# Attention and ternary FFN on eight cores: in the first token block, VectorE's copies of the next xT go ahead of the rounding of w_down

## The chip, the cores and the metric

One Trainium2 chip, eight NeuronCores on two dies (cores 0 to 3 and 4 to 7). Each core takes two of the sixteen sequences and works alone; there is no exchange between cores. The time is the device time of the slowest core in microseconds. Of the kernel before, three runs gave a median of 427.17 us (426.35 to 427.36).

## The reference

For x of shape (16, 1024, 256), in float32:

```
xn = layernorm(x)
# attention, 16 heads of 16
ct_q = xn @ Wd_q + b;   q = heads(ct_q @ Wu_q + b) + heads(rope(ct_q @ Wq_r + b))
ct_kv = xn @ Wd_kv + b; k = heads(ct_kv @ Wu_k + b) + heads(rope(xn @ Wk_r + b))
v = heads(ct_kv @ Wu_v + b)
s = softmax(q k^T / sqrt(16 + 128 + 128)) v @ Wo + b
# gate: two ternary linear layers (256 -> 1024 -> 256) around a gelu
ternary_linear(x, w): alpha = mean|w|; w_t = sign(w) * (|w| > 0.5 alpha)
                      return (x / (rms(x) + 1e-8)) @ w_t^T
g = silu(ternary_linear(gelu(ternary_linear(xn, w_up)), w_down))
out = x + s * g
```

## The kernel before

A core's two sequences are 2048 tokens. The first part (`project`) goes over them in N = 4 blocks of 512 tokens, m = 0 to 3. In a block, n being the one after m:

- `transpose_xn(n)` (TensorE, L509) turns the normalised tokens, VectorE copies the result from PSUM to `xT` (`read_xT`, L939, two copies of 128x512), and TensorE makes the compressed `ct` for q and for k, v from it (`compress`, L525, `bank<-xT,pack`). ScalarE reads these (`read_ct`, L754).
- From `ct` and `xT` come q and k (`q_angles`, `k_angles`, then `q_rest`, `k_rest` on TensorE; `with_angles` L971 and `with_rest` L980 on VectorE; `rotate` L1150 on GpSimd). q and k are stored as an upper float16 half (`upper_heads`, ScalarE) and a lower one (`lower_heads`, GpSimd L1173: `low_q`, then `low_k`). `largest` (VectorE L987) takes the largest absolute value of q or k of a block into `qk_max`, which is read at the end of the program.
- The gate's hidden layer goes in eight slots f = 0 to 7: `up(m, f)` (TensorE, L525, `bank<-yT,wup_t`), gelu, square and a float16 copy (`hidden`, ScalarE L791 to L810), the lower half of the hidden value (`lower_hidden`, VectorE L950), the sum of squares (odd slots on VectorE L958, even slots on GpSimd L1143), and `down(m, f)` (TensorE, L589). The input of `up`, `yT`, is made from `y` and its two float16 parts; GpSimd makes the lower one (`lower_part`, L1134), and TensorE turns both (`transpose_y`, L519).

The weights w_up and w_down are rounded to -1, 0, 1 in the kernel, during block 0: ScalarE sums the absolute values, TensorE totals them, and VectorE makes the limits, a mask (`negative_weights`, L891) and then the rounded weights (`round_weights`, L897, 128x2048, from two float32 tensors in SBUF). The semaphore `ternary` counts mask and rounding: 2 after w_up, 4 after w_down. `down(0, 0)` waits for `ternary` 4.

The order on each engine is written out by hand: every engine has a queue in order of its program, and the pieces above stand in it as `first_slots(m)` (f = 0 to 3) and `second_slots(m)` (f = 4 to 7) say on TensorE and VectorE, and `slots(m)` on ScalarE and GpSimd. On VectorE block 0 has a branch of its own in `first_slots`, at whose end stand the values, the rounding of w_down, `largest(0, 0)`, the two copies of `xT` of block 1, and `lower_hidden(0, 3)`:

```
read_values(0, 1)
round_weights(1, "wdn")
largest(0, 0)
read_xT(1, 0)
read_xT(1, 1)
lower_hidden(0, 3)
```

On TensorE `transpose_xn(1)` ends `first_slots(0)`, and `second_slots(0)` begins with `up(0, 4)`, `compress(1, 0)`, `compress(1, 1)`, `down(0, 0)`, `up(0, 5)`. On GpSimd the two `lower_heads` are followed by `add_squares(0, 4)`, `lower_part(1)` and the factors of the layer norm of block 2. The second part (`attend`) is the attention proper, 8 groups of four heads, in which ScalarE's exponentials (L1655) and TensorE's products (L1525, L1567) run side by side.

Of the kernel before, what the change touches and what calls it, by code (L numbers as in the profile page):

```python
# [286 lines left out]
def project(nc, sem, sb, ctx, B, c, v_ones, gate, qk_max, shared, sc, sources, wup, wdn, x, halves_d, full_d):  # L287
# [24 lines left out]
    summed, totalled, limits, ternary = sem("abs_summed"), sem("abs_totalled"), sem("limits"), sem("ternary")  # L312
# [20 lines left out]
    def high(name, b, tokens):  # L333

        return sc.q_rows[:, b, :, tokens] if name == "q" else high_k[:]
# [73 lines left out]
    def region(*u):  # L409
        return bank[bank_of[u]][:]  # L410
# [13 lines left out]
    def tokens_of(n):  # L424
        return slice(n % HB * BT, (n % HB + 1) * BT)
# [437 lines left out]
    def _(dve):  # L863
        def statistics(n):

            if n:
                dve.wait_ge(x_loaded[n % 2], 16 * ((n + 1) // 2))
                dve.wait_ge(y_ready, n)
                dve.wait_ge(xn_ready, NT * n)
            for t in range(NT):  # L870
                if not n:
                    dve.wait_ge(first_x_loaded[t // (NT // 2)], 16)
                nc.vector.bn_stats(stats[:, t], x_s[:, n % 2, t]).then_inc(stat_done, 1)
            dve.wait_ge(stat_done, NT * n + NT)
            for t in range(NT):
                nc.vector.bn_aggr(mv[:, t], stats[:, t]).then_inc(mv_done, 1)

        def limits_of(i):

            at = slice(i, i + 1)  # L880
            dve.wait_ge(totalled, i + 1)
            nc.vector.tensor_scalar(limit[:, at], shared[:, at], 0.5 / (D * F), None, ALU.mult).then_inc(limits, 1)
            nc.vector.tensor_scalar(minus_limit[:, at], shared[:, at], -0.5 / (D * F), None, ALU.mult
                                    ).then_inc(limits, 1)

        def negative_weights(i, name):

            dve.wait_ge(limits, 2 * i + 2)
            if i:
                dve.wait_ge(ternary, 2)  # L890
            nc.vector.tensor_scalar(below, raw[name], minus_limit[:, i:i + 1], None, ALU.is_lt).then_inc(ternary, 1)  # L891

        def round_weights(i, name):

            dve.wait_ge(ternary, 2 * i + 1)
            flat = c[name][:].rearrange("p a b -> p (a b)")
            nc.vector.scalar_tensor_tensor(flat, raw[name], limit[:, i:i + 1], below, ALU.is_gt,  # L897
                                           ALU.subtract).then_inc(ternary, 1)
# [37 lines left out]
        def read_xT(n, k):  # L936

            dve.wait_ge(mm["xT"], 2 * n + k + 1)
            nc.vector.tensor_copy(xT[:, k], region("xT", n, k)).then_inc(rd["xT"], 1)  # L939

        def read_second_yT(n):

            dve.wait_ge(mm["yT"], 2 * n + 2)
            nc.vector.tensor_copy(yT[:, n % 2, 1].rearrange("p a t -> p (a t)"), region("yT1", n, 0).bitcast(F16)
                                  ).then_inc(rd["yT1"], 1)

        def lower_hidden(m, f):

            dve.wait_ge(hhi_ready, KF * m + f + 1)
            nc.vector.tensor_tensor(h_parts[:, 1, f], region("up", m, f), h_parts[:, 0, f], ALU.subtract  # L950
                                    ).then_inc(rd["up"], 1)
            if f > 1 and f % 2:
                k = ADDS * m + f // 2 - 1
                dve.wait_ge(sq_ready, KF * m + f + 1)
                if k:
                    dve.wait_ge(added[1], k)
                total = sq_sum[m % 2][:, 1]
                nc.vector.tensor_tensor(total, total, sq[:, 1, k % 2], ALU.add).then_inc(added[1], 1)  # L958

        def with_angles(n, i):  # L960

            name, e = "qk"[i // 2], i % 2
            bias, tokens = c[("bqr", "bkr")[i // 2]][:, e:e + 1], tokens_of(n)
            if n and e == 0:

                dve.wait_ge(stored["full"], 32 * n)
                dve.wait_ge(low_ready, 2 * n - 1 + i // 2)
                dve.wait_ge(qk_max_ready, 2 * n - 1 + i // 2)
            dve.wait_ge(mm["qk"], 8 * n + i + 1)
            ps = region("qk", n, i)  # L970
            nc.vector.scalar_tensor_tensor(rot[name][:, 2 * e:2 * e + 2], ps.unsqueeze(1).broadcast_to([P, 2, BT]), bias,  # L971
                                           c["angles"][:, :, tokens], ALU.add, ALU.mult).then_inc(rd["qk"], 1)

        def with_rest(n, i):

            name, e = "qk"[i // 2 - 2], i % 2
            bias = c[("buq", "buk")[i // 2 - 2]][:, e:e + 1]
            dve.wait_ge(mm["qk"], 8 * n + i + 1)
            dve.wait_ge(rope_ready, 4 * n + i - 3)
            nc.vector.scalar_tensor_tensor(full[name][:, e], region("qk", n, i), bias, rope[name][:, e],  # L980
                                           ALU.add, ALU.add).then_inc(rd["qk"], 1)

        def largest(n, j):

            name = "qk"[j]
            dve.wait_ge(rd["qk"], 8 * n + 6 + 2 * j)
            nc.vector.tensor_reduce(qk_max[:, 2 * n + j:2 * n + j + 1], full[name].rearrange("p e t -> p (e t)"),  # L987
                                    AX.X, ALU.max, apply_absolute_value=True).then_inc(qk_max_ready, 1)

        def read_values(n, i):  # L990

            dve.wait_ge(mm["v"], 2 * n + i + 1)
            for j in range(2):
                t = 2 * i + j
                ps = region("v", n, i)[:, j * D:(j + 1) * D]
                nc.vector.tensor_tensor(v_ones[:, n // HB, n % HB * NT + t, :, 0:HD],
                                        ps.rearrange("p (h c) -> p h c", c=HD),
                                        c["buv"].rearrange("p (h c) -> p h c", c=HD), ALU.add).then_inc(rd["v"], 1)

        def mean_square(m):  # L1000

            dve.wait_ge(mm["ss"], m + 1)
            nc.vector.tensor_scalar(ms["mean"][:], region("ss", m, 0)[:, 0:NT], 1.0 / F, None, ALU.mult
                                    ).then_inc(rd["ss"], 1)

        def first_slots(m):
            n = m + 1
            with_rest(m, 4)
            lower_hidden(m, 0)
            with_rest(m, 5)  # L1010

            with_rest(m, 6)
            lower_hidden(m, 1)
            if m:
                mean_square(m - 1)
            with_rest(m, 7)
            if m == 0:
                limits_of(1)
                negative_weights(1, "wdn")

            if m == 0:
                read_values(0, 0)
                lower_hidden(0, 2)
                read_values(0, 1)
                round_weights(1, "wdn")
                largest(0, 0)

                read_xT(1, 0)
                read_xT(1, 1)
                lower_hidden(0, 3)  # L1030
                return
            if n < N:
                read_xT(n, 0)
            lower_hidden(m, 2)
            if n < N:
                read_xT(n, 1)
            largest(m, 0)

            read_values(m, 0)
            lower_hidden(m, 3)  # L1040
            read_values(m, 1)

        def second_slots(m):
            n = m + 1
            lower_hidden(m, 4)
            if n + 1 < N:
                statistics(n + 1)

            with_angles(n, 0)
            lower_hidden(m, 5)  # L1050
            with_angles(n, 1)

            lower_hidden(m, 6)
            read_second_yT(n)
            largest(m, 1)

            with_angles(n, 2)
            lower_hidden(m, 7)
            with_angles(n, 3)
# [34 lines left out]
        for m in range(N):  # L1094
            first_slots(m)
            if m == 0:
                dve.wait_ge(loaded["angles_loaded1"], 16 * len(sources["angles_loaded1"]))
            if m + 1 < N:
                second_slots(m)
# [3 lines left out]
    def _(pool):  # L1103
# [62 lines left out]
        def lower_heads(n, j):  # L1166

            name = "qk"[j]
            pool.wait_ge(high_ready, 2 * n + j + 1)
            if n and name == "q":  # L1170

                pool.wait_ge(stored["low"], 32 * n)
            nc.gpsimd.tensor_tensor(low[name][:], full[name], high(name, n // HB, tokens_of(n)), ALU.subtract  # L1173
                                    ).then_inc(low_ready, 1)
# [724 lines left out]
```

## Time and profile before

| | |
|---|---|
| median of 3 runs | 427.17 us (426.35 to 427.36) |
| the profiled execution's own time | 428.0 us |
| its span, from the first to the last instruction, slowest core (core 0) | 426.2 us |
| spans of the eight cores | 422.0 to 426.2 us |
| first part, on core 0 | to about 157 us |
| attention, on core 0 | from 162.9 us |

The own time is the span and 1.8 us around it. Times in the views are from the first instruction of the core shown. In the timelines a row is one or several instructions in a row, with start, duration, engine, line, operation, output<-inputs, shape, how many, and in brackets how long the engine had been idle before and what ended that. Durations of matmuls are modelled to the end of the pipeline, so a row's end lies a little behind the start of the next.

### The profile page before, as it was taken

The page shows a single profiled execution, that of the slowest core. Times are in us where ns is not written, and L with a number is a line of the kernel's source. Part 1 is how long each engine was busy: PE and PEld are TensorE (multiplying, and loading weights), DVE is VectorE, ACT ScalarE, POOL GpSimd, SP SyncE. Part 2 cuts the span into 40 slices and gives each one's busy share as a digit, 9 for nine tenths or more (in the row PEclk, how much of TensorE's full clock was granted, in tenths as well). Part 3 has the DMA queues.
Part 4 walks back from the last instruction along what each step waited for, and adds up shares of the span by engine and source line. Part 5 has one row for each costly group of instructions (what it writes and reads, how often), then busy time and mean ns, then how long its engine had stood idle before and what let it go on. Part 6 is the DMA issues. An engine that isn't in the chain of part 4 may idle for free.

```text
span 426.2 us, 6629 instructions; the slowest of 8 cores (422.0 to 426.2 us)
## 1 busy us (share of the span) xinstructions
PE 387.4 (91%) x2490; PEld 151.6 (36%) x2490; DVE 200.3 (47%) x332; ACT 343.7 (81%) x431; POOL 117.1 (27%) x105
## 2 busy tenths in 40 slices
PE   9894999999999987999888889999999999999991
PEld 9442456557557651111111112222222221323240
DVE  3799485896685731121002342113641233755652
ACT  2469277777656566999999999999999999999940
POOL 5069843974953720000170000000000260000012
PEclk9899799999999976999999999999999999999997
DMA  7916203254434102001402204104004405002103
GB/s 187 311 67 173 75 1 123 79 137 150 107 103 148 51 6 50 2 2 25 127 1 48 78 2 87 38 2 99 29 0 107 118 6 143 0 17 36 25 0 108
DMA packets 24439, 30.54 MB, mean 72 GB/s; under 512 B 5104, under 2 KB 17200, under 8 KB 24400
## 3 DMA queue, kind: packets, MB, share of 16 engines
q1 hardware_dynamic: 24400, 30.04, 25.8%
q8 instruction: 22, 0.36, 0.4%
q14 instruction: 17, 0.14, 0.1%
HBM read 15.50 MB, written 10.55 MB: 61 GB/s over the span
## 4 chain that ended last, share of the span: by engine, by line
PE 34%; ACT 22%; issue 3%; DVE 1%; POOL 1%; POOLq 0%
ACT probs L1655 22%; PE sums L1525 18%; PE scores L1567 8%; PE shared L1541 5%; PE shared L168 1%; PE sums L1573 1%; DVE raw L1678 1%; POOL x_r L1836 1%; PE scores L1594 0%; PE sums L1594 0%; DVE gated_bias L1718 0%; PE shared L1608 0%; DVE probs L1737 0%; POOLq L1230 0%; PE scores L1616 0%
## 5 line engine op out<-in xcount | busy, mean ns | idle before, releaser
L1655 ACT ACTIVATE probs<-scores 128x1024 f32<-128x1024 f32 x256 | 240.8, 1067 | 6.4 <-PE scores L1567 4.0
L1525 PE MATMUL sums<-probs,v_ones 128*32 128x512 f32 x1024 | 136.4, 604 | 15.5 <-ACT probs L1655 13.1
L1567 PE MATMUL scores<-stack_q,stack_k 49*128 49x512 f16 x512 | 80.7, 384 | 2.8 <-PEq L229 2.8
L1825 POOL TENSOR_TENSOR gated_bias<-gate_s,bo_s 128x1024 f32<-128x1024 f32 x4 | 9.6, 2392 | 169.0 <-DMA x_r<-in_x 168.6
L1525 PEld LDWEIGHTS sums<-probs,v_ones 128*32 128x32 f32 x1024 | 20.5, 107 | 74.3 <-ACT probs L1655 73.3
L1678 DVE COPY raw<-sums 128x512 f32<-128x512 f32 x16 | 11.1, 692 | 75.2 <-PE sums L1525 75.2
L791 ACT ACTIVATE bank<-bank 128x512 f32<-128x512 f32 x32 | 18.8, 587 | 33.1 <-PE bank L525 33.0
L1567 PEld LDWEIGHTS scores<-stack_q,stack_k 49*128 49x128 f16 x512 | 16.2, 94 | 69.9 <-ACT probs L1655 54.5
L525 PE MATMUL bank<-xT,pack 128*128 128x512 f32 x64 | 34.1, 669 | 7.0 <-DVE xT L939 7.0
L1750 DVE TENSOR_TENSOR gated<-shared,gate_s 128x256 f32<-128x256 f32 x28 | 11.8, 422 | 59.0 <-PE shared L1541 59.0
L1541 PEld LDWEIGHTS shared<-wo_s,o 128*128 128x128 f32 (+1 forms) x112 | 16.6, 187 | 47.0 <-issue 43.6
L525 PE MATMUL bank<-yT,wup_t 128*128 128x512 f16 x128 | 32.8, 379 | 0.3 <-DVE rot_q L971 0.3
L1700 DVE RECIPROCAL den_s<-den_s 128x256 f32<-128x256 f32 (+1 forms) x16 | 28.0, 1752 | 0.6
L1541 PE MATMUL shared<-wo_s,o 128*128 128x128 f32 (+1 forms) x112 | 27.3, 326 | 0.0
L950 DVE TENSOR_TENSOR h_parts<-bank,h_parts 128x512 f16<-128x512 f32 x32 | 22.0, 686 | 8.0 <-ACT h_parts L810 7.4
L525 PE MATMUL bank<-ct,pack 128*128 128x512 f32 x48 | 24.3, 598 | 0.0
L1836 POOL TENSOR_TENSOR x_r<-x_r,probs 128x512 f32<-128x512 f32 x3 | 4.3, 1438 | 67.3 <-DVE probs L1737 67.3
L589 PE MATMUL shared<-wdn_t,h_parts 128*128 128x256 f16 x128 | 19.2, 273 | 1.7 <-DVE h_parts L950 1.6
L525 PEld LDWEIGHTS bank<-xT,pack 128*128 128x128 f32 x64 | 13.0, 213 | 19.8 <-issue 13.4
L589 PE MATMUL bank<-wdn_t,h_parts 128*128 128x256 f16 x128 | 19.2, 273 | 0.0
L810 ACT CAST h_parts<-bank 128x512 f16<-128x512 f32 x32 | 18.6, 580 | 0.0
L525 PEld LDWEIGHTS bank<-yT,wup_t 128*128 128x128 f16 x128 | 12.3, 98 | 16.9 <-issue 8.5
(148 smaller groups left out, 450.7 us busy)
## 6 DMA issues: line engine op xcount, KB each, us to landing
stack_q<-q_halves SPq DMA_DIRECT2D x48, 64.0 KB, 2.2
stack_k<-k_halves SPq DMA_DIRECT2D x48, 64.0 KB, 2.2
q_full<-rot_q SPq DMA_DIRECT2D x4, 512.0 KB, 3.8
k_full<-rot_k SPq DMA_DIRECT2D x4, 512.0 KB, 3.2
x_r<-in_x SPq DMA_DIRECT2D x4, 512.0 KB, 4.7
out<-x_r SPq DMA_DIRECT2D x8, 256.0 KB, 3.1
den_s<-raw SPq DMA_DIRECT2D x28, 64.0 KB, 2.3
o<-raw SPq DMA_DIRECT2D x28, 64.0 KB, 2.3
```

What stands on the lines that cost most here:

```text
L525: last = nc.tensor.matmul(out, w, m, start=(j == 0), stop=(j == len(pairs) - 1))
L589: last = nc.tensor.matmul(out, h_parts[:, i, f, t * P:(t + 1) * P], c["wdn"][:, f], start=(f == 0 and i == 0 and t % 2 == 0), stop=(f == K ...
L791: nc.scalar.activation(h, h, ACT.Gelu).then_inc(gelu_done, 1)
L810: nc.scalar.copy(h_parts[:, 0, f], h).then_inc(hhi_ready, 1)
L950: nc.vector.tensor_tensor(h_parts[:, 1, f], region("up", m, f), h_parts[:, 0, f], ALU.subtract).then_inc(rd["up"], 1)
L1525: last = nc.tensor.matmul(sums[32 * j:32 * j + 32], v_ones[:, b, s % KT, g * GH + j], probs[:, s % 2, j], start=(s % KT == 0), stop=(s % K ...
L1541: mm = nc.tensor.matmul(projected[:, columns], o[rows, k, t * P:(t + 1) * P], wo_s[rows, k, columns], start=True, stop=True)
L1567: mm = nc.tensor.matmul(scores[:, slot(G, s, i), r], sc.stack["k"][rows, g, col, s % KT * P:(s % KT + 1) * P], sc.stack["q"][rows, g, col, ...
L1655: nc.scalar.activation(probs[:, n % 2, 2 * i:2 * i + 2], scores[:, (2 * n + i) % RING], ACT.Exp, scale=SCORE_SCALE).then_inc(exp_done, 1)
L1678: nc.vector.tensor_copy(raw[:, G % 2, half * BT:(half + 1) * BT], sums[:]).then_inc(evacuated, 1)
L1700: nc.vector.reciprocal(den[rows, k, at], den[rows, k, at]).then_inc(rden_ready, 1)
L1750: nc.vector.tensor_tensor(to, projected, gate[:, b, t // NT, t % NT], ALU.mult).then_inc(y_free, 1)
```

## The change

In block 0, VectorE does the two copies of `xT` of block 1 ahead of the rounding of w_down; `largest(0, 0)` goes behind `lower_hidden(0, 4)`, into `second_slots(0)`; and GpSimd's `lower_heads` for k of block 0 waits for `ternary` 4, which is the end of that rounding.

```diff
@@ VectorE, first_slots, m == 0
                 read_values(0, 1)
-                round_weights(1, "wdn")
-                largest(0, 0)
 
                 read_xT(1, 0)
                 read_xT(1, 1)
+                round_weights(1, "wdn")
                 lower_hidden(0, 3)
                 return
@@ VectorE, second_slots
             lower_hidden(m, 4)
+            if m == 0:
+                largest(0, 0)
             if n + 1 < N:
                 statistics(n + 1)
@@ GpSimd, lower_heads
             pool.wait_ge(high_ready, 2 * n + j + 1)
+            if n == 0 and name == "k":
+
+                pool.wait_ge(ternary, 4)
             if n and name == "q":
```

VectorE's queue around the rounding, from the last of the values to the statistics of block 2, before (`bank` is a PSUM tile, `wdn_t` the rounded w_down, `gate_s` holds w_down and its mask):

```order
L996 TENSOR_TENSOR v_ones<-bank,buv_s 128x16x16
L897 SCALAR_TENSOR_TENSOR wdn_t<-gate_s,limit 128x2048 [waits ternary]
L987 TENSOR_REDUCE qk_max<-rot_q 128x1 [waits qk_read]
L939 COPY xT<-bank 128x512 [waits xT_in_psum] x2
L950 TENSOR_TENSOR h_parts<-bank,h_parts 128x512 [waits hhi_ready]
L958 TENSOR_TENSOR sq_sum<-sq_sum,sq 128x512 [waits sq_ready]
L950 TENSOR_TENSOR h_parts<-bank,h_parts 128x512 [waits hhi_ready,angles_loaded1]
L873 BN_STATS stats<-x_s 128x6 [waits xn_ready,y_ready,x_loaded0]
```

and now:

```order
L996 TENSOR_TENSOR v_ones<-bank,buv_s 128x16x16
L939 COPY xT<-bank 128x512 [waits xT_in_psum] x2
L897 SCALAR_TENSOR_TENSOR wdn_t<-gate_s,limit 128x2048 [waits ternary]
L950 TENSOR_TENSOR h_parts<-bank,h_parts 128x512 [waits hhi_ready]
L958 TENSOR_TENSOR sq_sum<-sq_sum,sq 128x512 [waits sq_ready]
L950 TENSOR_TENSOR h_parts<-bank,h_parts 128x512 [waits hhi_ready,angles_loaded1]
L987 TENSOR_REDUCE qk_max<-rot_q 128x1 [waits qk_read]
L873 BN_STATS stats<-x_s 128x6 [waits xn_ready,y_ready,x_loaded0]
```

The copies pass two instructions, the rounding stands behind them, and the largest of q has gone three further back, behind slots 3 and 4.

GpSimd's queue in block 0, from the squares of slot 2 to the first factors of block 2, in the changed kernel, where lines have moved by one to four (`low_k` is the lower half of k, `y_parts` the lower part of y of block 1):

```order
L1144 TENSOR_TENSOR sq_sum<-sq_sum,sq 128x512 [waits sq_ready]
L1177 TENSOR_TENSOR low_q<-rot_q,q_rows 128x1024 [waits high_ready]
L1177 TENSOR_TENSOR low_k<-rot_k,high_k 128x1024 [waits ternary,high_ready]
L1144 TENSOR_TENSOR sq_sum<-sq_sum,sq 128x512 [waits even_added,sq_ready]
L1135 TENSOR_TENSOR y_parts<-y,y_parts 128x1024 [waits yhi_ready]
L1112 TENSOR_TENSOR ln_var<-mean_var,ln_eps 128x8 [waits xn_ready,y_ready,mv_done]
```

Nothing moves there; `low_k` has one more wait, and the squares of slot 4, the lower part of y and the factors stand behind it.

## Rows read from the trace of the kernel before

**Rows 1.** The page, busy time of the engines (share of the span, instructions).
```profile
PE 387.4 (91%) x2490; PEld 151.6 (36%) x2490; DVE 200.3 (47%) x332; ACT 343.7 (81%) x431; POOL 117.1 (27%) x105
```

**Rows 2.** Spans and mean granted TensorE clock of the cores.
```profile
core 0: 426.2 us, clock 0.965
...
core 3: 423.6 us, clock 0.969
```

**Rows 3.** Waits from 30 to 60 us, core 0 (us in total, times, longest).
```profile
PE bank L525 <- DVE xT L939: 5.1, 1, 5.1
```

**Rows 4.** Timeline of TensorE, core 0: start, duration, what.
```profile
24.63 1.88 PE L525 MATMUL bank<-xT,pack 128*128 128x512 f32 x4
...
35.19 1.82 PE L509 MATMUL bank<-pack,xn 128*128 128x128 f32 x8 [0.79 <-ACT xn L721]
36.84 1.03 PE L525 MATMUL bank<-yT,wup_t 128*128 128x512 f16 x4
42.96 6.35 PE L525 MATMUL bank<-xT,pack 128*128 128x512 f32 x8 [5.09 <-DVE xT L939]
49.14 0.60 PE L589 MATMUL shared<-wdn_t,h_parts 128*128 128x256 f16 x4
...
50.02 1.03 PE L525 MATMUL bank<-yT,wup_t 128*128 128x512 f16 x4
...
54.34 0.61 PE L519 MATMUL bank<-eye_s,y_parts 128*128 128x128 f16 x8
...
56.10 1.03 PE L525 MATMUL bank<-yT,wup_t 128*128 128x512 f16 x4
```

**Rows 5.** Stretches of core 0: busy time of each engine, then granted clock (PEclk).
```profile
43.00:49.50 6.50, 6.50 (x12) 2.80 (x13) 3.63 (x11) 0.84 (x2) 5.84 (x8) 0.59 0.40 121
...
120.00:140.00 20.00, 19.90 (x105) 11.92 (x104) 13.74 (x20) 11.26 (x22) 9.56 (x9) 1.00 0.34 116
...
155.00:160.00 5.00, 5.00 (x16) 2.52 (x16) 0.16 (x1) 2.01 (x4) 2.23 (x3) 0.50 0.02 7
```

**Rows 6.** Timeline of VectorE, core 0.
```profile
18.42 2.35 DVE L897 SCALAR_TENSOR_TENSOR wup_t<-h_parts,limit,gate_s 128x2048 f16<-128x2048 f32 x1
...
36.75 3.82 DVE L897 SCALAR_TENSOR_TENSOR wdn_t<-gate_s,limit 128x2048 f16<-128x2048 f32 x1
40.50 1.21 DVE L987 TENSOR_REDUCE qk_max<-rot_q 128x1 f32<-128x1024 f32 x1
41.63 1.27 DVE L939 COPY xT<-bank 128x512 f32<-128x512 f32 x2
42.82 0.68 DVE L950 TENSOR_TENSOR h_parts<-bank,h_parts 128x512 f16<-128x512 f32 x1
43.42 0.91 DVE L958 TENSOR_TENSOR sq_sum<-sq_sum,sq 128x512 f32<-128x512 f32 x1
...
44.86 1.39 DVE L873 BATCH_NORM_STATS2 stats<-x_s 128x6 f32<-128x256 f32 x4
...
52.04 1.28 DVE L971 SCALAR_TENSOR_TENSOR rot_q<-bank,pack,angles 128x1024 f32<-128x1024 f32 x1 [5.38 <-PE bank L525]
53.24 0.68 DVE L950 TENSOR_TENSOR h_parts<-bank,h_parts 128x512 f16<-128x512 f32 x1
```

**Rows 7.** Timeline of GpSimd, core 0.
```profile
36.31 2.12 POOL L1173 TENSOR_TENSOR low_q<-rot_q,q_rows 128x1024 f16<-128x1024 f32 x1
38.39 4.17 POOL L1173 TENSOR_TENSOR low_k<-rot_k,high_k 128x1024 f16<-128x1024 f32 x1
42.53 1.26 POOL L1143 TENSOR_TENSOR sq_sum<-sq_sum,sq 128x512 f32<-128x512 f32 x1
43.75 2.57 POOL L1134 TENSOR_TENSOR y_parts<-y,y_parts 128x1024 f16<-128x1024 f32 x1
```

**Rows 8.** Timeline of ScalarE, core 0.
```profile
46.78 0.69 ACT L754 ACTIVATE ct<-bank,pack 128x512 f32<-128x512 f32 x1 [4.04 <-PE bank L525]
```

**Rows 9.** Timeline of TensorE, core 3.
```profile
41.41 5.40 PE L525 MATMUL bank<-xT,pack 128*128 128x512 f32 x8 [2.68 <-DVE xT L939]
```

## The prediction

> **What bounds the kernel now.** I read the busy time first: TensorE is at work for 387.4 of 426.2 us, 91% [rows 1], so what counts is where it stands still or runs slowly. The spans of the cores say which core sets the time: core 0, by over 1 us [rows 2]. Then the waits between 30 and 60 us, because the change lies there: TensorE waits once, for 5.1 us, for VectorE's copy of `xT` [rows 3]. The timeline of TensorE places it. The transposes of the next block end at 37.01 (35.19 + 1.82), `up(0, 4)` ends at 37.87, and the two `compress` start at 42.96 after 5.09 us of nothing [rows 4]. VectorE's timeline shows why. It was free at 36.75, a quarter of a microsecond before the transposes were done, but had the rounding (3.82 us) and the largest of q (1.21) ahead of the copies, which began at 41.63 [rows 6]. None of the two is wanted by `compress`.
>
> The wait has a second price. After it the granted clock averages 0.59 in the stretch from 43.0 to 49.5 us, so most of it is at the lower level, 1.2 of 2.4 GHz, and the eight `compress` records take 6.35 us, where four of the same form took 1.88 earlier [rows 4, 5]. From there TensorE does not stop: 19.90 of 20 us busy at clock 1.00 still at 120 to 140 us [rows 5]. A gain that TensorE has at 50 us is thus carried to the end of the first part, unless another engine falls behind.
>
> **The copies.** They need the transposes, so they start at 37.0. In the trace `compress` began 1.33 us after the first copy did (42.96 - 41.63) [rows 4, 6], so it begins at 38.33 instead of 42.96: **4.63 us**. `up(0, 4)` ends at 37.87, which leaves 0.46 us of idle time. Beside the copies `low_q` runs on GpSimd until 38.43 (36.31 + 2.12) [rows 7]; the copies ran beside `low_k` before and took 0.64 each, so I add nothing.
>
> **The clock.** Rows overlap by the modelled end: 42.96 + 6.35 is 49.31, and `down` starts at 49.14, so 0.17. Eight records at full clock take twice 1.88 - 0.17, or 3.42 us from start to start; they took 6.18 [rows 4]. The idle time of 0.79 us at 35.19 did not lower the clock of core 0 (`up(0, 4)` took its usual 1.03) [rows 4], and 0.46 is less, so I take the full **2.76 us**. The bounds are 0 (it falls all the same) and 2.76. Together TensorE is 7.39 us early at `down(0, 0)`: 38.33 + 3.42 = 41.75 instead of 49.14.
>
> **The rounding.** It starts at 38.2, behind the copies. How long it takes, the two rows of L897 say: 2.35 for w_up, 3.82 for w_down beside GpSimd's lower halves [rows 6]. The second reads as turns: it began at 36.75, `low_q` ended at 38.43, and 2.14 later, at 40.57, it ended; `low_k`, which began at 38.39, ended 1.99 after that, at 42.56, as if each had stood still for the other [rows 6, 7]. Now `low_q` ends 0.2 us after the rounding's start and `low_k` is held back, so 2.35 and a little: it ends at 40.7, with 42.0 (38.2 + 3.82) as the upper bound. TensorE wants it at 41.75. Nothing to pay, 0.3 at the bound.
>
> **GpSimd's queue.** `low_k` starts at 40.7, takes 2.1 (bounds 2.0 and 4.17) and ends at 42.8, against 42.56 before: what the wait costs is what the turn had cost already. Behind it stand the squares (1.24 from start to start) and the lower part of y (2.57), so that is ready at 46.6 [rows 7]. TensorE asks for it at the first `transpose_y`, 54.34 - 7.39 = 46.95 [rows 4]. No wait, with 0.3 us to spare. Ahead of this wait stands nothing new. The factors of block 2 wait for VectorE's statistics, as before. SyncE's queue has the store of `low_k` and then the load of x of block 3, both about 0.3 us later; that x is first read a block later.
>
> **ScalarE.** It ended `hidden(0, 4)` at 42.74 (46.78 - 4.04) and then had nothing; `compress(1, 0)` will now be done before that. So `ct` is read at 42.74 + 0.69 = 43.43 [rows 8]. `q_angles` asks at 41.75 + 0.88 (`down`) + 0.86 (`up(0, 5)`) = 43.49 [rows 4]. No wait, 0.1 to spare.
>
> **VectorE behind the rounding.** From 40.7: `lower_hidden(0, 3)` 0.60 to 41.3; then the odd squares (L958), which read two SBUF tensors while `low_k` runs. Before, such an add took 0.91 and ended 0.54 after GpSimd's add did (43.79) [rows 6, 7]. If the turns hold, it ends at 42.8 + 0.54 = 43.35; if the engines only slow each other, near 42.1. By the first: `lower_hidden(0, 4)` 43.95, the largest of q (1.13) 45.1, statistics (1.8 with the four short instructions behind, to 46.66 before) 46.9, `with_angles(1, 0)` (1.20) 48.1, `lower_hidden(0, 5)` (0.60) 48.7 [rows 6]. `up(0, 7)` needs this for its bank and comes at 56.10 - 7.39 = 48.71 [rows 4]. I put 0.2 us on this knife edge. The largest of q has no reader there but the rewriting of q, which is `with_angles(1, 0)` itself behind it in the same queue. The Trainium skill's page SBUF — State Buffer, section Who interferes with whom, says that a VectorE instruction with two SBUF inputs and a GpSimd instruction that reads SBUF exclude each other for the whole instruction, whoever starts first, and that one with at most one SBUF input does not contend. It speaks against this change in one point, that the add of squares would now stand behind all of `low_k`: 0.2 us by it, and nothing if the two only shared.
>
> **Sum.** Core 0 gains 4.63 + 2.76 - 0.2 = 7.2 and would end at 419.0. It need not stay the slowest. Core 3 waited only 2.68 us, and its eight records took 5.40 [rows 9]; it gains at most 2.68 + (5.40 - 3.6) = 4.5, or 4.3 with a fifth of a microsecond for its own edges, and ends at 423.6 - 4.3 = 419.3 [rows 2]. The slowest of the two sets 419.3, 6.9 less than 426.2. The profiled execution had 428.0, 1.8 around its span and 0.83 above the median of the runs: 421.1 for such an execution, and **420.3** on the median's scale (427.17 - 6.9). What a measurement of this kernel can tell from no change is 0.3%, 1.3 us.
>
> **The rivals.** *The clock is not won back (0.13).* The first term holds, but TensorE goes to 1.2 GHz all the same, in `compress` or in a short wait behind it. For it: after the stretch of this change the clock is at 0.50 again at 155 to 160 us [rows 5], and core 3 had slow records after only 2.68 us [rows 9]. Against it: 0.79 us cost nothing. The price is the second term, 427.17 - 6.9 + 2.8 = 423.1.
>
> *GpSimd becomes what TensorE waits for (0.10).* If the rounding is as slow as it was (42.0), `low_k` too (4.17) and the squares and y take 1.24 and 2.57, y is ready at 50.0, 3.1 us behind the 46.95 of the transposes, and 0.3 are lost at `down(0, 0)`: 423.7. For it: `low_k` did take 4.17. Against it: its length is accounted for by the rounding, which no longer runs beside it.
>
> *Given back later (0.04).* The gain arrives at 150 us, but another core or the handover to the attention, where the clock is at 0.50 [rows 5], takes most of it. That would need over 5.6 us lost at a handover that was at the lower level before, too: 426 to 428.
>
> *Slower (0.02).* The same queue of GpSimd, but with VectorE and GpSimd blocking each other instruction by instruction, through `low_k`, squares and y. It decides against the change only if y is ready after 54.34, and is slower by 1.3 us if after 55.6. From 42.0 the three would have to take 13.6 us where they took 7.9 (38.39 to 46.32) with the blocking of before [rows 7]; the time would be 428.5. No row comes near.
>
> **How the numbers follow.** The forecast has 0.71. Its own range is 418.8 (VectorE's edge costs nothing, core 3 gains in full, the end of the first part falls well) to 421.8 (small waits of 0.3 to 0.5 each at `q_angles`, `transpose_y` and `up(0, 7)`). To hold 8 in 10 the range takes in the clock rival and most of the GpSimd one: 418.8 to 423.6. All three of these are faster by over 1.3 us: 0.94. The third rival is the 0.04 of no change, the last the 0.02 of slower.
>
> **What would show it.** In the changed profile: the copies right behind the transposes, at about 37.0; TensorE's gap before `compress` at most 0.5 us instead of 5.09; clock 1.00 from 38 to 50 us, and the eight records in about 3.6 us; the rounding near 2.4 us instead of 3.82, `low_k` near 2.1 instead of 4.17; `down(0, 0)` near 41.8; the odd squares of slot 3 stretched to about 2 us; `up(0, 7)` near 48.8. I am wrong if TensorE shows a new gap over 1 us ahead of a `transpose_y`, `up(0, 7)` or `q_angles`, if the clock falls between 38 and 60 us, or if TensorE's lead at 60 us is no longer there at 150.

## The result, and the profile after

The changed kernel took 419.47 us (median; 419.14 to 420.11), the kernel before 426.96 us in the same measurement: ratio 0.9828 with a 95% interval of 0.981 to 0.9845, 7.5 us less. 420.3 had been forecast. In some executions of these kernels several cores show a lower clock than the others and the time is 20 us or more longer; such executions are left out of all times and ratios below.

The profiled execution took 419.55 us. Its spans, and its mean granted clock (core, span, clock):

```profile
core 0: 417.2 us, clock 0.978
...
core 3: 416.7 us, clock 0.984
core 4: 417.8 us, clock 0.976
```

Core 3, which I had named as the one that gains least, gained 6.9 us (423.6 in [rows 2] to 416.7), and the slowest core is now core 4. The timeline of TensorE of the changed kernel, core 0, to be read beside [rows 4] (start, duration, what):

```profile
34.09 1.82 PE L509 MATMUL bank<-pack,xn 128*128 128x128 f32 x8 [0.79 <-ACT xn L721]
35.75 1.03 PE L525 MATMUL bank<-yT,wup_t 128*128 128x512 f16 x4
37.19 3.70 PE L525 MATMUL bank<-xT,pack 128*128 128x512 f32 x8 [0.41 <-DVE xT L939]
40.72 0.60 PE L589 MATMUL shared<-wdn_t,h_parts 128*128 128x256 f16 x4
...
42.46 1.02 PE L525 MATMUL bank<-ct,pack 128*128 128x512 f32 x2
...
45.91 0.61 PE L519 MATMUL bank<-eye_s,y_parts 128*128 128x128 f16 x8
...
47.68 1.03 PE L525 MATMUL bank<-yT,wup_t 128*128 128x512 f16 x4
...
144.36 0.61 PE L589 MATMUL shared<-wdn_t,h_parts 128*128 128x256 f16 x4 [1.63 <-DVE h_parts L950]
145.24 2.48 PE L601 MATMUL bank<-ones_s,gate_s 128*128 128x1 f32 x16
147.58 3.57 PE L677 MATMUL bank<-wup_t 128*128 128x512 f16 x8
```

The gap ahead of `compress` is 0.41 us instead of 5.09, and the eight records last 3.70 instead of 6.35. After that no row carries a wait until 144.36, where the last `down` waits 1.63 us for VectorE, as it did before. The clock agrees: stretches of core 0 (busy time of TensorE, its weight loads, VectorE, ScalarE, GpSimd, then the granted clock), beside [rows 5]:

```profile
38.00:43.00 5.00, 5.00 (x21) 2.59 (x20) 5.00 (x5) 4.94 (x9) 3.37 (x2) 1.00 0.16 54
43.00:49.50 6.50, 6.50 (x47) 4.10 (x45) 6.47 (x14) 4.66 (x9) 5.87 (x9) 1.00 0.44 124
```

1.00 is the level of 2.4 GHz; before, 0.59 stood in the second of these stretches. VectorE, core 0, beside [rows 6]:

```profile
35.84 1.29 DVE L939 COPY xT<-bank 128x512 f32<-128x512 f32 x2
37.05 2.44 DVE L897 SCALAR_TENSOR_TENSOR wdn_t<-gate_s,limit 128x2048 f16<-128x2048 f32 x1
39.41 0.68 DVE L950 TENSOR_TENSOR h_parts<-bank,h_parts 128x512 f16<-128x512 f32 x1
40.01 2.30 DVE L958 TENSOR_TENSOR sq_sum<-sq_sum,sq 128x512 f32<-128x512 f32 x1
42.24 0.68 DVE L950 TENSOR_TENSOR h_parts<-bank,h_parts 128x512 f16<-128x512 f32 x1
42.84 1.20 DVE L987 TENSOR_REDUCE qk_max<-rot_q 128x1 f32<-128x1024 f32 x1
43.97 1.39 DVE L873 BATCH_NORM_STATS2 stats<-x_s 128x6 f32<-128x256 f32 x4
...
46.85 0.68 DVE L950 TENSOR_TENSOR h_parts<-bank,h_parts 128x512 f16<-128x512 f32 x1
```

The copies follow the transposes; the rounding takes 2.44 us instead of 3.82; the add of squares behind it takes 2.30. GpSimd (first four rows) and ScalarE (last), core 0, beside [rows 7, 8]:

```profile
35.21 2.12 POOL L1177 TENSOR_TENSOR low_q<-rot_q,q_rows 128x1024 f16<-128x1024 f32 x1
39.63 2.13 POOL L1177 TENSOR_TENSOR low_k<-rot_k,high_k 128x1024 f16<-128x1024 f32 x1 [2.29 <-DVE wdn_t L897]
41.72 1.72 POOL L1144 TENSOR_TENSOR sq_sum<-sq_sum,sq 128x512 f32<-128x512 f32 x1
43.40 2.13 POOL L1135 TENSOR_TENSOR y_parts<-y,y_parts 128x1024 f16<-128x1024 f32 x1
```

```profile
41.52 1.28 ACT L754 ACTIVATE ct<-bank,pack 128x512 f32<-128x512 f32 x2
```

What each stage gave can be read from the start times of a few rows. On each core I took the starts of the transposes of block 1, of `compress`, of the first `down`, of the transposes of block 2, of the last `down` (the one behind the 1.63 us wait), and of the first scores of the attention. The differences, in us:

```
                         start   transp.  compress  to the     to the    hand-  attention  span
                         -up     to       to first  transp.    last      over
                                 compress down      of block 2 down
before, core 0           35.19    7.77     6.18      21.70     81.95     10.08   263.33   426.2
after,  core 0           34.09    3.10     3.53      21.70     81.94      9.58   263.26   417.2
before, mean of 8 cores  34.35    7.44     5.87      21.69     81.95      9.64   262.80   423.7
after,  mean of 8 cores  33.95    3.09     3.54      21.69     81.95      9.41   262.92   416.6
```

The gain is made in the columns "transp. to compress" and "compress to first down", 4.67 + 2.65 = 7.3 us on core 0 and 4.35 + 2.33 = 6.7 in the mean, and the 103.6 us behind them have the same length to 0.01 us. Core 0's span fell by more, 9.0 us, because its start-up and its handover happened to be 1.1 and 0.5 us shorter. Nothing was changed in these: in the kernel before, start-up ends between 33.2 and 35.4 us, the handover takes 8.9 to 10.2 and the attention 261.8 to 263.5, depending on the core.

### The profile page after: what moved, and what is told of

Its sections match the earlier page's. It is cut to its first block, busy times and chain, and to the rows that moved or that the text cites. A ratio compares the mean times of both kernels' runs of the same rounds, so it can differ in the third digit from the quotient of the medians.

```text
span 417.8 us, 6630 instructions; the slowest of 8 cores (415.2 to 417.8 us)
## 1 busy us (share of the span) xinstructions
PE 383.8 (92%) x2490; PEld 150.7 (36%) x2490; DVE 200.3 (48%) x332; ACT 343.5 (82%) x431; POOL 115.4 (28%) x105
## 4 chain that ended last, share of the span: by engine, by line
PE 35%; ACT 22%; issue 3%; DVE 1%; POOL 1%; POOLq 0%
ACT probs L1659 22%; PE sums L1529 19%; PE scores L1571 8%; PE shared L1545 6%; PE shared L168 1%; DVE raw L1682 1%; PE sums L1577 1%; POOL x_r L1840 1%; PE scores L1598 0%; PE sums L1598 0%; DVE gated_bias L1722 0%; PE shared L1612 0%; DVE probs L1741 0%; POOLq L1234 0%; PE scores L1620 0%
## 5 line engine op out<-in xcount | busy, mean ns | idle before, releaser
L525 PE MATMUL bank<-xT,pack 128*128 128x512 f32 x64 | 29.9, 598 | 1.8 <-DVE xT L939 1.8
L175 DVE TENSOR_REDUCE maxima<-shared 128x16 f32<-128x512 f32 x8 | 5.5, 694 | 24.2 <-PE shared L168 24.2
```

What stands on the lines that cost most here:

```text
L525: last = nc.tensor.matmul(out, w, m, start=(j == 0), stop=(j == len(pairs) - 1))
```

## The experiments

The two theories. T: the copies (4.67 us) and the clock that does not fall (2.65) are the whole gain; behind the copies the place of the largest of q does not matter, and GpSimd's wait does nothing. Its rivals say that one of these two is needed, or that the clock is not a matter of the gap.

**a1_no_pool_wait.** The changed kernel without GpSimd's wait:

```diff
-            if n == 0 and name == "k":
-                pool.wait_ge(ternary, 4)
```

> The changed kernel without GpSimd's wait for the rounding. Theory T (the copies and the clock make the whole gain; the wait only writes down a turn that the two engines took anyway): the lower half of k begins near 37.3 us, as soon as that of q ends, takes about 4.2 us instead of 2.13, the rounding stays at 2.4 to 2.7, and the time is that of the changed kernel within 0.3%. Rival R (the wait is needed: GpSimd gets there first): the rounding takes 3.8 to 4.5 us, ends after 41 us, TensorE waits 0.3 to 1 us at the first product of w_down, and the time is 0.3 to 1 us above the changed kernel's.

Measured: 419.52 us, ratio to before 0.9827 (0.9809 to 0.9846), the changed kernel's. The cores of the profiled execution are of two kinds. Six are as T has it; VectorE's and GpSimd's timelines of core 1:

```profile
37.01 2.44 DVE L897 SCALAR_TENSOR_TENSOR wdn_t<-gate_s,limit 128x2048 f16<-128x2048 f32 x1
```

```profile
37.26 4.18 POOL L1174 TENSOR_TENSOR low_k<-rot_k,high_k 128x1024 f16<-128x1024 f32 x1
```

The rounding is as short as with the wait. `low_k` begins 0.25 us behind it and is simply longer: it ends at 41.44, 2.1 us after the rounding. On cores 4 and 6 the transposes had waited longer for ScalarE (1.22 and 1.06 us instead of 0.8), so the copies and the rounding began later, `low_q` was done before them, and `low_k` began ahead of the rounding, by 0.20 and 0.02 us. There rival R's mechanism came. VectorE, GpSimd and TensorE of core 6:

```profile
37.06 4.26 DVE L897 SCALAR_TENSOR_TENSOR wdn_t<-gate_s,limit 128x2048 f16<-128x2048 f32 x1
```

```profile
37.04 2.13 POOL L1174 TENSOR_TENSOR low_k<-rot_k,high_k 128x1024 f16<-128x1024 f32 x1
```

```profile
41.42 0.60 PE L589 MATMUL shared<-wdn_t,h_parts 128*128 128x256 f16 x4 [0.52 <-issue]
```

The rounding took 4.26 us there and 4.07 on core 4, and TensorE waited 0.52 and 0.33 us at the first product of w_down, which needs the rounding (the profile names no releaser there, hence `issue`). Neither was the slowest core, so the time does not show it. With the wait, core 7 of the changed kernel, whose transposes had waited 1.20 us, kept a rounding of 2.34 us and no wait. So on most cores the rounding is short because it starts when `low_q` is nearly done, and GpSimd's wait only writes the turn down; on a core whose transposes come late the wait saves 0.3 to 0.5 us. T is right on the time and wrong that the wait does nothing.

**b3_only_pool_wait.** The kernel before with GpSimd's wait for `ternary` 4 added.

> The kernel before with only GpSimd's wait for the end of the rounding. T: the lower half of k takes 2.1 instead of 4.17 us and ends at the same 42.6 to 42.8 us, the rounding stays at 3.8 because it is the lower half of q that holds it up; ratio 1.000. Rival (the rounding is held up by the lower half of k, too): the rounding is shorter by 0.5 us or more, the copies as much earlier, ratio 0.997 to 0.999.

Measured: 426.71 us, ratio 0.999 (0.998 to 0.9999). The rounding took 3.83 us, `low_k` 2.12 from 41.03 on. These are core 0's; the rounding took 3.82 to 3.84 on all cores. So `low_q` alone had made the rounding long. The ratio is at the edge of no change; the gap ahead of `compress` is 5.08 us as before.

**a2_largest_stays.** The changed kernel with the largest of q between the rounding and slot 3:

```diff
                 round_weights(1, "wdn")
+                largest(0, 0)
                 lower_hidden(0, 3)
...
-            if m == 0:
-                largest(0, 0)
```

> The changed kernel with the largest of q right behind the rounding, ahead of slot 3's lower half. T: one instruction of 1.13 us on VectorE moves by two places; slot 3's lower half is ready at about 41.1 us instead of 40.0 and is asked for at 41.6, the odd squares then begin later and meet less of the lower half of k, so what stands behind is no later; same time as the changed kernel within 0.3%. Rival (VectorE's queue sets TensorE's pace behind the copies): a new wait of 0.3 to 1.1 us before up(0, 5) or up(0, 7) and that much more time.

Measured: 419.62 us, 0.9837 (0.9816 to 0.9858). The add of squares began at 42.11 on core 2 and took 1.18 us instead of 2.30, since it met only the end of `low_k` (40.61 to 42.75): the 1.13 us that stood ahead of it came out of its own wait. T held: behind the rounding the largest of q costs nothing at either place. One core lost clock all the same, core 0, on which the transposes had waited 1.80 us for ScalarE: 4.33 us from `compress` to `down` instead of 3.54, without a wait ahead of `compress`.

**b1_only_largest.** The kernel before with only the largest of q moved; rounding and copies stay in their order.

```diff
                 round_weights(1, "wdn")
-                largest(0, 0)
...
             lower_hidden(m, 4)
+            if m == 0:
+                largest(0, 0)
```

> The kernel before with only the largest of q moved behind slot 4; the rounding is still ahead of the copies. T: the copies come 1.13 us earlier, TensorE's gap is 3.96 instead of 5.09 us, and the clock still falls: 1.1 us less than before (ratio 0.997), plus up to 1 us if the lower level covers less of compress. Rival (the largest of q costs nothing there, or something behind takes the 1.1 us back): ratio 1.000.

Measured: 424.77 us, ratio 0.995 (0.9935 to 0.9965). The gap is 3.96 us on five of the cores and shorter where the transposes came late (3.4 on two, 2.65 on one), and in the profiled execution the clock still falls on all (TensorE, core 5):

```profile
39.99 6.52 PE L525 MATMUL bank<-xT,pack 128*128 128x512 f32 x8 [3.96 <-DVE xT L939]
```

In the profiled execution the mean of the spans is 1.2 us below the one before (423.7 to 422.5), as T says. The median of the times fell by 2.1, and the mean of all spans by 1.8 (423.5 to 421.7), for which T has only its "up to 1 us" of clock. In three of the five other executions four cores ended at 418.3 to 419.7 us with a mean clock of 0.985 or 0.986, while no core of the kernel before is above 0.983 in any. It looks as if the clock did not fall on these four, but there is no trace of these executions, so it stays open.

**b2_fill.** The kernel before with work for TensorE in its gap:

```diff
             up(m, 4)
+            if m == 0:
+                pe.wait_ge(limits, 4)
+                for i in range(20):
+                    nc.tensor.matmul(shared[:, 0:P], c["ones"][:], c["ones"][:], start=True, stop=True)
             compress(n, 0)
```

> The kernel before with 20 products of ones (128x128, float32, results not used) on TensorE in its 5.1 us gap, between up(0, 4) and compress(1, 0); the output is unchanged. T (the second term of the gain is the clock, lowered by the gap): the granted clock stays at 1.00 to 50 us, the eight compress records take 3.7 us instead of 6.35, and the time falls by 2.0 to 2.8 us (ratio 0.994 to 0.995). Rival (the clock falls by itself at that place, or the products only delay compress): the clock still shows 0.5 there, ratio 0.998 to 1.002.

Measured: ratio 0.9929 (0.9904 to 0.9955). TensorE, core 0:

```profile
35.96 4.63 PE L650 MATMUL shared<-ones_s 128*128 128x128 f32 x40
41.21 3.70 PE L525 MATMUL bank<-xT,pack 128*128 128x512 f32 x8 [0.63 <-DVE xT L943]
```

On six cores `compress` starts as late as before (7.77 us behind the transposes), yet takes 3.70 us. It was 3.4 to 3.5 us from `compress` to the first `down` on all eight cores, 5.87 in the mean of before. So the second term is the clock, and the gap's being empty is what lowers it. The products left the copies where they were, so the first term was not gained. On cores 2 and 5 the transposes had waited 1.64 and 1.80 us, and the clock had fallen before the gap (`up(0, 4)` took 1.91 us). The products ran slowly there and `compress` began 0.8 us later than on the others: filling a gap has a price when the clock is low already.

**a5_largest_ahead.** The changed kernel with the largest of q ahead of the copies:

```diff
-
+                largest(0, 0)
                 read_xT(1, 0)
                 read_xT(1, 1)
...
-            if m == 0:
-                largest(0, 0)
```

> The changed kernel with the largest of q ahead of the copies. T: VectorE reaches the copies 1.1 us later, about 0.95 us of that behind the end of the transposes; TensorE's gap is 1.4 us instead of 0.41. If so short a gap leaves the clock at 1.00, the time is 0.9 to 1.1 us above the changed kernel's (ratio to before 0.985); if the clock falls after it as after the long gap, 3 to 4 us above (ratio 0.990 to 0.992).

Measured: 419.83 and 420.97 us; two times are too few for a ratio. The rows decide: gap 1.27 to 1.34 us, and 3.53 or 3.54 us from `compress` to `down` on all cores. A microsecond of gap cost a microsecond there and no clock. The rounding, which now begins when `low_q` is long done, took 2.34 us on all cores, its length without company.

**c1_two_ahead.** The changed kernel with two spare reductions ahead of the copies:

```diff
     blocks = sb("blocks", [P, H])
+    spare = sb("spare", [P, 2])
...
-
+                dve.wait_ge(rd["qk"], 6)
+                for i in range(2):
+                    nc.vector.tensor_reduce(spare[:, i:i + 1], full["q"].rearrange("p e t -> p (e t)"), AX.X, ALU.max,
+                                            apply_absolute_value=True)
                 read_xT(1, 0)
                 read_xT(1, 1)
```

> The changed kernel with two spare reductions of q (1.13 us each from start to start, results not used) on VectorE ahead of the copies; the output is unchanged. TensorE's gap becomes 0.41 + 2.26 - 0.2 = 2.5 us. Two readings of the clock: if gaps under 3 us leave it at 1.00, compress takes 3.54 us on all cores and the time is 2.1 us above the changed kernel's; if it can fall after such a gap, compress takes 4 to 6.5 us on some or all cores and the time is 2.5 to 5 us above.

Measured: ratio 0.988 (0.986 to 0.990). The same gap left one core at full clock and not another. TensorE, core 5 and then core 6:

```profile
39.01 5.40 PE L526 MATMUL bank<-xT,pack 128*128 128x512 f32 x8 [2.47 <-DVE xT L940]
```

```profile
39.53 3.70 PE L526 MATMUL bank<-xT,pack 128*128 128x512 f32 x8 [2.46 <-DVE xT L940]
```

From `compress` to `down` six cores took 1.6 to 1.9 us more than the changed kernel, two nothing. Six of the eight had a gap of 2.17 to 2.47 us, and five of these paid. Of the other two, core 4 had only 1.64 us (its transposes came late) and paid nothing; on core 2 the clock had fallen before the gap, after a wait of 1.70 us ahead of the transposes. The second reading held.

**c2_round_twice.** The changed kernel with the rounding done twice:

```diff
     blocks = sb("blocks", [P, H])
+    spare = sb("spare", [P, 2])
...
             flat = c[name][:].rearrange("p a b -> p (a b)")
+            if name == "wdn":
+                nc.vector.scalar_tensor_tensor(xn[:].rearrange("p t d -> p (t d)").bitcast(F16), raw[name], limit[:, i:i + 1], below, ALU.is_gt, ALU.subtract)
             nc.vector.scalar_tensor_tensor(flat, raw[name], limit[:, i:i + 1], below, ALU.is_gt,
```

> The changed kernel with w_down's rounding done twice in a row on VectorE (the first time into xn, which is free then); the output is unchanged. It tests the margins behind the rounding: its end moves from 39.4 to 41.8 us (core 0's times). Theory T (TensorE asks for it at 40.72, for the lower part of y at 45.91, which was ready at 45.53): a new wait of 1.1 us at the first product of w_down, the lower part of y ready 2.35 us later, at 47.9, against 47.0 asked for, so a second wait of about 0.9, in sum 1.5 to 2.5 us over the changed kernel, clock unchanged. Rival (there is slack in the queues that the rows do not show): under 1 us.

Measured: ratio 0.9846 (0.9826 to 0.9865). TensorE, core 0, shows both waits:

```profile
42.14 0.60 PE L590 MATMUL shared<-wdn_t,h_parts 128*128 128x256 f16 x4 [0.96 <-issue]
...
48.13 0.62 PE L520 MATMUL bank<-eye_s,y_parts 128*128 128x128 f16 x8 [0.64 <-POOL y_parts L1138]
```

From `compress` to the transposes of block 2 the cores lost 2.16 us in the mean (4.65 + 22.74 against 3.54 + 21.69), within T's 1.5 to 2.5, so the margins were about those read from the rows. The time says less: the median is 0.9 us above the changed kernel's, in the rival's range, and the slowest core's span grew by 0.6 only, 417.8 to 418.4. The attention was 0.9 us shorter in the mean of that execution, for a reason that I have not found, so the test rests on the rows.

**a3_fill_handover.** The changed kernel with products in the 1.63 us wait at the end of block 3, into the bank that slot 6 has left:

```diff
+            pe.wait_ge(rd["up"], KF * N - 1)
+            for i in range(7):
+                nc.tensor.matmul(bank[0][:], c["wup"][:, 0, 0:P], c["wup"][:, 1, 0:BT], start=True, stop=True)
             down(m, KF - 1)
             sum_of_squares(m)
```

> The changed kernel with 7 products (128x512, float16, results not used) on TensorE in its wait of 1.63 us for the last lower half of the hidden value in block 3; the output is unchanged. Theory H (that wait is what lowers the clock at the handover on the cores that are slowest): the last sum of squares takes 1.84 us on all cores instead of up to 2.96, the slowest core ends 0.5 to 1.1 us earlier, ratio to before about 0.980 to 0.981 where the changed kernel has 0.983. Rival (the clock falls there for another reason, or the end of the handover is set by loads and barriers): same as the changed kernel within 0.1%.

Measured: 418.78 us, ratio 0.9805 (0.979 to 0.982). The intervals of this and of the changed kernel overlap, and the slowest core of the profiled execution ended at 417.7 against 417.8, so a gain in time is not shown. The handover is: from the last `down` to the first scores it took 8.94 to 8.96 us on all eight cores, where the changed kernel had 8.95 to 10.13, with more than 9.1 on six. TensorE, core 4:

```profile
145.47 1.84 PE L601 MATMUL bank<-ones_s,gate_s 128*128 128x1 f32 x16
```

In that H held: with the wait filled the clock stayed up on all cores, and where it had fallen the handover was up to 1.2 us longer. That the slowest core gains 0.5 to 1.1 us by it did not show.

## Why the prediction came out as it did

- **The copies, 4.63 us**: 4.67 on core 0 (7.77 to 3.10), the gap 0.41 where 0.46 was forecast.
- **The clock, 2.76 us**: 2.65 (6.18 to 3.53, where 3.42 had been worked out); b2_fill shows it alone. The rival in which the clock falls all the same did not come in the profiled execution. It was nearer than my argument against it. That 0.79 us had cost nothing was right, but I had not looked at the other cores, whose transposes sometimes wait longer: after 1.80 us of that, core 0 of a2_largest_stays lost 1.0 us to the clock with the copies in their new place, and on core 1 of b3_only_pool_wait the clock fell after 1.22 us. In the changed kernel's profiled execution the longest such wait was 1.20 us, on core 7, so that no core lost anything was in part luck. Core 3 of the kernel before, which I had named for its 2.68 us gap, showed this already. Its clock fell a first time before that gap, after 1.80 us ahead of the transposes, where `up(0, 4)` took 1.91 us instead of 1.03; it was back at 1.00 from 39 us on and fell again in `compress` (TensorE, core 3, before):

```profile
34.95 2.07 PE L509 MATMUL bank<-pack,xn 128*128 128x128 f32 x8 [1.80 <-ACT xn L721]
36.81 1.91 PE L525 MATMUL bank<-yT,wup_t 128*128 128x512 f16 x4
```

- **The rounding**, "2.35 and a little": 2.44, in turns with `low_q`: 2.34 where `low_q` was done before it (a5), 3.83 where `low_q` had begun 0.4 us ahead of it (b3), and 4.07 and 4.26 where `low_k` began ahead of it (a1). It was done 1.3 us before TensorE asked for it.
- **GpSimd's queue**: the lower part of y was ready at 45.53, asked for at 45.91; 0.38 us to spare where 0.3 was forecast. c2 used this margin up, and TensorE then waited 0.64 us at the place that the GpSimd rival names.
- **ScalarE**: `q_angles` started at 42.46, 1.74 us behind `down`'s start, without a wait, as computed (0.88 + 0.86).
- **VectorE behind the rounding**: the add of squares "if the turns hold" was to end 0.54 us after `low_k`, which ended at 41.76; the next instruction started at 42.24. The Trainium skill's rule (SBUF — State Buffer, Who interferes with whom), that such an add and a GpSimd instruction that reads SBUF exclude each other, agrees with the 2.30 us that it took, and with 1.18 in a2. (For the other half that the prediction cites, that one SBUF input does not contend, the page excepts VectorE's two-port modes.) The 0.2 us that I had put on `up(0, 7)` was not paid: `lower_hidden(0, 5)` was ready at 47.45 (its successor's start) and `up(0, 7)` started at 47.68.
- **The sum** is where a step failed: that core 3, put down for a gain of at most 4.5 us, would set the time at 419.3. It gained 6.9. Its wait was shorter before because, in that one execution, its transposes had waited 1.8 us for ScalarE, as on core 7, and because its clock fell ahead of the wait, so that transposes and `up(0, 4)` together took 1.1 us longer. Neither belongs to the core: a wait of 1.8 us stood on core 0 in a2, on core 6 in b1 and on core 5 in b2, and in the changed kernel all eight cores had the same 3.1 us from transposes to `compress`. I took a peculiarity of one execution for one of the core. Core 0's own two terms without the reserve, 7.39, would have given 419.8 on the median's scale against 419.47 measured. The rest, 0.3 us, is less than what start-up, handover and attention vary by. The forecast of 420.3 thus lies close for the most part because the copies and the clock were sized right.

## What to carry to other kernels

Look at the queue of the engine that ends TensorE's wait: what stands there ahead of the instruction that TensorE needs, and when is each of these needed itself? The rounding had over a microsecond of slack behind the copies, and the largest of q much more. Price such a wait twice, once for itself and once for the clock of what follows; the second price was 2.3 us in the mean here for gaps of mostly 5 us, and nothing for most gaps up to 1.5. If the order cannot be changed, products whose results nobody reads are worth a trial in the gap (b2_fill; a3_fill_handover cured the rows but showed no sure gain in time). Read every core before you say that a rival's mechanism did not come: in a1 it had come on two of eight, and the time did not tell. Before naming the slowest core of the next version, compare the same gap on all cores and ask whether a difference comes back in another execution.

## What the runs showed of the hardware

- TensorE's clock after a wait in dense work, in the profiled executions of all eleven kernels. Ahead of the transposes of block 1: after 0.9 us or less it fell on none of 67 cores; after 1.04 to 1.54 us on 2 of 14 (1.22 and 1.42 us, both in b3, while 1.54 left it up in a3); after 1.64 to 1.80 us on 5 of 7. Ahead of `compress`, on cores that were at full clock: not after 1.27 to 1.34 us (eight cores, a5) nor after 1.64 (one, c1); after 2.17 to 2.47 on five of six (c1); after 2.65 to 5.10 on all. In the changed kernel it fell within about 3 us behind the last `down`'s wait of 1.63 us on six of eight cores. So no single length of a gap decides.
- The lower half of k, with two SBUF inputs on GpSimd, took 2.13 us alone and 4.18 beside the rounding, while the rounding took 2.44, so whoever had started first was not slowed. When `low_q` had started first, it was the rounding that took 3.83, and when `low_k` had started first, by as little as 0.02 us, 4.26.
- Copies of 128x512 from PSUM took 1.29 us for two beside `low_q` on GpSimd, 1.27 beside `low_k`, and 1.28 to 1.29 with GpSimd idle (c1): these do not hinder each other.
